# The feed-forward permutation as DMA copies, both halves of the columns in lockstep

## The diff under test

The matrix `twist` goes. SyncE instead copies the upper 64 partitions of each chunk of `xn` to the lower 64 of a buffer `turned`, and the lower to the upper, with two DMA copies per chunk and cycle; the signs move into the scalars c0 and c1, through a column `sign`. From the second cycle on, the two halves are in the same cycle, with their matrices interleaved. In the first cycle the global branch is spread between the first matrices of the block. The folding starts at the end of the first cycle and goes on in the second cycle and after the third. Eight small copies for block b (`sp_halves`) are issued after those of block a's feed-forward. Block e shares semaphores with block b. The buffer `turned` lies behind `h3`.

```diff
@@ -136,7 +136,9 @@
         for name in ("e_gate", "e_up"):
             sp.dma_start(k[name][:, :, :], dram[name].rearrange("e h d -> h e d")).then_inc(self.late_in, 16)
         sp.dma_start(k["e_down"][:, :, :], dram["e_down"].rearrange("(g e) d h -> (e d) g h", e=2)).then_inc(self.late_in, 16)
-        sp.wait_ge(self.made, self.TWIST_MADE)
+    def sp_halves(self, sp):
+        k = self.k
+        sp.wait_ge(self.made, self.IDENT_MADE)
         for half, whole in (("ident_h", "identb"), ("hide_q", "mask_q")):
             for j in range(2):
                 for h in range(2):
...
@@ -175,10 +178,6 @@
         pool.wait_ge(made, 1)
         pool.affine_select(out=k["row_of"][:, :, :], in_=k["row_of"][:, :, :], compare_op=ALU.not_equal, fill=1.0,
                            base=0, pattern=[[-1, TPC], [0, TW]], channel_multiplier=1).then_inc(made, 1)
-        for b, (source, sign) in enumerate(((64, 1.0), (96, -1.0), (0, -1.0), (32, 1.0))):
-            block_b = k["twist"][:, 32 * b:32 * b + 32]
-            pool.affine_select(out=block_b, in_=block_b, compare_op=ALU.not_equal, fill=sign,
-                               base=-source, pattern=[[-1, 32]], channel_multiplier=1)
         pool.affine_select(out=k["ident"][:, :], in_=k["ident"][:, :], compare_op=ALU.not_equal, fill=1.0,
                            base=0, pattern=[[-1, P]], channel_multiplier=1)
         pool.affine_select(out=k["identb"][:, :], in_=k["identb"][:, :], compare_op=ALU.not_equal, fill=1.0,
...
@@ -356,12 +356,8 @@
                 rows = slice(H3 * c, H3 * c + H3)
                 pe.matmul(ps[:, c, :], k["cn_w4"][rows, :], self.h3[rows, :], start=True, stop=True).then_inc(self.w4_done, 1)
 
-        def twist(c):
-            pe.matmul(ps[:, NC + c, :], k["twist"][:, :], chunk(xn, c), start=True, stop=True).then_inc(self.tw_done, 1)
-
         if self.first:
             pe.wait_ge(k["constants"].early_in, Constants.EARLY_IN)
-            pe.wait_ge(k["constants"].made, Constants.TWIST_MADE)
         for s in range(self.start, self.end):
             if s > self.start or not begun:
                 w1(s, 0)
@@ -370,55 +366,64 @@
                 for c in (2, 3):
                     self.norm.pe_spread(pe, self.ln, c, c)
             if s > self.start:
-                w3(s - 1, 1)
-            w2(s, 0)
-            if s > self.start:
-                w4(s - 1, 1)
-            twist(0)
-            twist(1)
-            if s == self.start and self.first:
-                pe.wait_ge(k["constants"].lora_in, Constants.LORA_IN)
-                for b, (name, a_t, b_m, _) in enumerate(lora_parts):
-                    for u in range(2):
-                        mm = pe.matmul(ps[:, self.LORA, P * b:P * b + P], k[a_t][:, u, :], k[b_m][:, u, :],
-                                       start=(u == 0), stop=(u == 1))
-                    mm.then_inc(self.bd_mm, 1)
-            w3(s, 0)
-            w1(s, 2)
-            w1(s, 3)
-            if s == self.start:
-                pe.wait_ge(self.summed, NC * self.use + NC)
-                for c in range(NC):
-                    mm = pe.matmul(ps[0:H2, self.GLOBAL, 0:1], k["gc_w1"][:, :], self.total[:, c:c + 1],
-                                   start=(c == 0), stop=(c == NC - 1))
-                mm.then_inc(self.g_mm, 1)
-            w4(s, 0)
-            if s == self.start:
-                if self.first:
+                w1(s, 2)
+                w2(s, 0)
+                w1(s, 3)
+                w3(s, 0)
+                w2(s, 1)
+                w4(s, 0)
+                w3(s, 1)
+                w4(s, 1)
+                if self.first and s == self.start + 1:
                     pe.wait_ge(self.bd_ready, 2)
                     for b, (name, _, _, w_t) in enumerate(lora_parts):
                         pe.matmul(ps[:, self.LORA, 2 * P + P * b:2 * P + P * b + P], k[w_t][:, :], k["bd"][name][:, :],
                                   start=True, stop=True, skip_group_check=True)
                         pe.matmul(ps[:, self.LORA, b:b + 1], k["bd"][name][:, :], k["b" + name + "1"][:, :],
                                   start=True, stop=True, skip_group_check=True).then_inc(self.w_mm, 1)
-                pe.wait_ge(self.g_act, 3 * self.use + 1)
-                pe.matmul(ps[0:H3, self.GLOBAL, 1:2], k["gc_w2"][:, :], self.g1[:, :], start=True, stop=True,
-                          skip_group_check=True).then_inc(self.g_mm, 1)
+                continue
+            w2(s, 0)
+            w1(s, 2)
+            pe.wait_ge(self.summed, NC * self.use + NC)
+            for c in range(NC):
+                mm = pe.matmul(ps[0:H2, self.GLOBAL, 0:1], k["gc_w1"][:, :], self.total[:, c:c + 1],
+                               start=(c == 0), stop=(c == NC - 1))
+            mm.then_inc(self.g_mm, 1)
+            w3(s, 0)
+            pe.wait_ge(self.g_act, 3 * self.use + 1)
+            pe.matmul(ps[0:H3, self.GLOBAL, 1:2], k["gc_w2"][:, :], self.g1[:, :], start=True, stop=True,
+                      skip_group_check=True).then_inc(self.g_mm, 1)
+            w1(s, 3)
+            pe.wait_ge(self.g_act, 3 * self.use + 2)
+            pe.matmul(ps[:, self.GLOBAL, 2:3], k["gc_w3"][:, :], self.g2[:, :], start=True, stop=True,
+                      skip_group_check=True).then_inc(self.g_mm, 1)
+            w4(s, 0)
             w2(s, 1)
-            if s == self.start:
-                pe.wait_ge(self.g_act, 3 * self.use + 2)
-                pe.matmul(ps[:, self.GLOBAL, 2:3], k["gc_w3"][:, :], self.g2[:, :], start=True, stop=True,
-                          skip_group_check=True).then_inc(self.g_mm, 1)
-                if self.first:
-                    pe.wait_ge(self.bias_ready, 2)
-                    pe.matmul(ps[:, self.LORA, 2:3], k["wproj1"][:, :], k["bias_v"][:, :], start=True, stop=True,
-                              skip_group_check=True).then_inc(self.w_mm, 1)
-                    pe.wait_ge(self.bias_ready, 3)
-                pe.wait_ge(self.g_act, 3 * self.use + 3)
-            twist(2)
-            twist(3)
-        w3(self.end - 1, 1)
-        w4(self.end - 1, 1)
+            w3(s, 1)
+            w4(s, 1)
+            if self.first:
+                pe.wait_ge(k["constants"].lora_in, Constants.LORA_IN)
+                pe.wait_ge(k["constants"].made, Constants.IDENT_MADE)
+                for b, (name, a_t, b_m, _) in enumerate(lora_parts):
+                    for u in range(2):
+                        mm = pe.matmul(ps[:, self.LORA, P * b:P * b + P], k[a_t][:, u, :], k[b_m][:, u, :],
+                                       start=(u == 0), stop=(u == 1))
+                    mm.then_inc(self.bd_mm, 1)
+        if self.first:
+            pe.wait_ge(self.bias_ready, 2)
+            pe.matmul(ps[:, self.LORA, 2:3], k["wproj1"][:, :], k["bias_v"][:, :], start=True, stop=True,
+                      skip_group_check=True).then_inc(self.w_mm, 1)
+
+    def sp(self, sp):
+        for s in range(self.start, self.end):
+            for c in range(NC):
+                if s > self.start:
+                    sp.wait_ge(self.updated, NC * (s - 1) + c + 1)
+                else:
+                    sp.wait_ge(self.norm.out, NC * self.ln + c + 1)
+                for a in range(2):
+                    sp.dma_start(chunk(self.turned[HALF * a:HALF * a + HALF, :], c),
+                                 chunk(self.xn[HALF - HALF * a:P - HALF * a, :], c)).then_inc(self.turned_in[c], 16)
 
     def act(self, act):
         nc, ps, k = self.nc, self.ps, self.k
@@ -454,32 +459,36 @@
             h1(s, 0)
             h1(s, 1)
             if s > self.start:
-                h3(s - 1, 1)
+                h1(s, 2)
+                h2(s, 0)
+                h1(s, 3)
+                h3(s, 0)
+                h2(s, 1)
+                th(s, 0)
+                th(s, 1)
+                h3(s, 1)
+                th(s, 2)
+                th(s, 3)
+                continue
             h2(s, 0)
-            if s > self.start:
-                th(s - 1, 2)
-                th(s - 1, 3)
+            h1(s, 2)
+            act.wait_ge(self.g_mm, 3 * self.use + 1)
+            nc.scalar.activation(self.g1[:, :], ps[0:H2, self.GLOBAL, 0:1], ACT.Gelu, bias=k["gc_b1"][:, 0:1],
+                                 scale=1.0 / N).then_inc(self.g_act, 1)
+            act.wait_ge(self.g_mm, 3 * self.use + 2)
+            nc.scalar.activation(self.g2[:, :], ps[0:H3, self.GLOBAL, 1:2], ACT.Gelu, bias=k["gc_b2"][:, 0:1])\
+                .then_inc(self.g_act, 1)
             h3(s, 0)
-            h1(s, 2)
+            act.wait_ge(self.g_mm, 3 * self.use + 3)
+            nc.scalar.activation(self.gt[:, :], ps[:, self.GLOBAL, 2:3], ACT.Tanh, bias=self.ghb3[:, 0:1], scale=0.5)\
+                .then_inc(self.g_act, 1)
             h1(s, 3)
-            if s == self.start:
-                act.wait_ge(self.g_mm, 3 * self.use + 1)
```

(120 more changed lines are left out.)

## The program it belongs to

```python
def coupled(x):                                     # x: (1, 2048, 128), layer-normed
    g  = x.mean(axis=1, keepdims=True)              # global branch: one column
    gf = sigmoid(gelu(gelu(g @ gc_w1 + gc_b1) @ gc_w2 + gc_b2) @ gc_w3 + gc_b3)
    out = x
    for _ in range(3):                              # cycles
        h = gelu(out @ cn_w1 + cn_b1)               # 128 -> 128
        h = gelu(h @ cn_w2 + cn_b2)                 # 128 -> 64
        h = gelu(h @ cn_w3 + cn_b3)                 # 64 -> 32
        tf = sigmoid(h @ cn_w4 + cn_b4)             # 32 -> 1
        coupling = 0.1 + adaptive_range * (0.7 * gf + 0.3 * tf - 0.5) * 2.0
        o_r, o_i, p_r, p_i = split(out, 4, axis=-1)
        out = out + coupling * concatenate([p_r, -p_i, -o_r, o_i], axis=-1)   # the permutation
    return out

x = x + 0.5 * coupled(layernorm(x))                 # block a
x = x + causal_attention(layernorm(x))              # block b
x = x + 0.5 * coupled(layernorm(x))                 # block c
x = x + 0.5 * experts(layernorm(x))                 # block d
x = x + lora_attention(layernorm(x))                # block e: q and v weights with a low-rank part
x = x + 0.5 * experts(layernorm(x))                 # block f
```

## Baseline

| | |
|---|---|
| time, median of 3 runs (range) | 1403.49 us (1400.11 to 1404.25) |
| profiled execution, its own time | 1402.42 us |
| its span | 1399.6 us |
| TensorE matmul busy | 1332.1 us (95%) |
| VectorE busy | 1162.5 us (83%) |
| ScalarE busy | 1054.4 us (75%) |
| mean granted TensorE clock | 0.972 of full speed |

### Its profile

One profiled execution on the slowest core, in us unless ns is written; L12 is line 12 of the kernel. 1 busy time (PEld: TensorE's weight loads), 2 busy tenths in 40 slices (PEclk: granted clock), 3 DMA queues, 4 the chain that ended last, 5 costly groups with the idle time before them and its releaser, 6 DMA issues.

```text
span 1399.6 us, 30111 instructions
## 1 busy us (share of the span) xinstructions
PE 1332.1 (95%) x11881; PEld 478.2 (34%) x11944; DVE 1162.5 (83%) x1531; ACT 1054.4 (75%) x2060; POOL 165.2 (12%) x446
## 2 busy tenths in 40 slices
PE   8988999999999999899899999999999999999989
PEld 4243333332333352534323333332333323323533
DVE  6657989999999265655899999999999999996454
ACT  3546887997999734423489999999999999998431
POOL 9124221111111100000200000000000000000000
PEclk9987999999999999999889999999999999999899
DMA  4033220300000000000412000000000000000000
GB/s 103 1 120 50 34 33 13 51 5 12 4 4 4 12 1 0 1 0 1 133 46 75 4 4 11 4 4 4 12 4 4 4 2 12 4 4 4 10 1 30
DMA packets 34684, 28.80 MB, mean 21 GB/s; under 512 B 15312, under 2 KB 31152, under 8 KB 34544
## 3 DMA queue, kind: packets, MB, share of 16 engines
q1 hardware_dynamic: 34544, 26.88, 8.2%
HBM read 17.03 MB, written 9.70 MB: 19 GB/s over the span
## 4 chain that ended last, share of the span: by engine, by line
PE 54%; DVE 39%; ACT 3%; issue 2%; DMA 1%; SPq 1%; POOL 0%; DVEq 0%; ACTq 0%
DVE m_blockmax L1390 34%; PE ps L1213 9%; PE ps L1268 8%; PE ps L1249 7%; PE ps L1272 6%; PE ps L587 3%; PE ps L598 3%; PE ps L588 2%; PE ps L249 2%; PE ps L331 2%; PE ps L236 1%; PE ps L360 1%; ACT m_prob L1363 1%; PE ps L242 1%; PE ps L1235 1%
## 5 line engine op out<-in xcount | busy, mean ns | idle before, releaser
L1390 DVE TENSOR_REDUCE m_blockmax<-ps 128x2 f32<-128x1024 f32 (+1 forms) x768 | 881.0, 1207 | 26.6 <-PE ps L1213 19.1
L1363 ACT ACTIVATE m_prob<-ps 128x512 f32<-128x512 f32 (+3 forms) x1664 | 846.0, 576 | 51.1 <-PE ps L1249 36.8
L1249 PE MATMUL ps<-m_q_max,m_k_all 64*128 64x512 bf16 (+3 forms) x1664 | 339.3, 369 | 0.6 <-ACT m_prob L1363 0.4
L1213 PE MATMUL ps<-m_k_all,m_q_all 64*128 64x512 bf16 (+3 forms) x1664 | 319.0, 382 | 20.8 <-DVE m_blockmax L1390 17.8
L1272 PE MATMUL ps<-m_prob,m_v_op 128*16 128x256 f32 x4096 | 321.0, 385 | 0.1
L1213 PEld LDWEIGHTS ps<-m_k_all,m_q_all 64*128 64x128 bf16 x1664 | 79.8, 93 | 346.2 <-DVE m_blockmax L1390 173.6
L1268 PE MATMUL ps<-m_prob,m_v_op 128*16 128x256 f32 (+3 forms) x2560 | 180.8, 355 | 1.6 <-ACT m_pv L1337 0.8
L1249 PEld LDWEIGHTS ps<-m_q_max,m_k_all 64*128 64x128 bf16 x1664 | 143.1, 94 | 90.7 <-ACT m_prob L1363 47.8
L1272 PEld LDWEIGHTS ps<-m_prob,m_v_op 128*16 128x16 f32 x4096 | 67.1, 94 | 134.0 <-issue 101.0
L1414 POOL CAST m_maxparts<-m_negmax 128x8 bf16<-128x8 f32 x64 | 14.1, 220 | 727.8 <-DVE m_negmax L1398 722.8
L697 ACT ACTIVATE m_prob<-ps 128x512 f32<-128x512 f32 x40 | 23.6, 594 | 72.3 <-PE ps L587 72.3
(11 more groups left out here) (222 smaller groups left out, 1046.8 us busy)
## 6 DMA issues: line engine op xcount, KB each, us to landing
ba_parts<-m_part SPq DMA_DIRECT2D x8, 384.0 KB, 2.7
ea_parts<-m_part SPq DMA_DIRECT2D x8, 384.0 KB, 2.6
m_k_all<-ea_parts SPq DMA_DIRECT2D x84, 32.0 KB
m_q_all<-ea_parts SPq DMA_DIRECT2D x84, 32.0 KB
m_k_all<-ba_parts SPq DMA_DIRECT2D x36, 64.0 KB
m_q_all<-ba_parts SPq DMA_DIRECT2D x36, 64.0 KB
ba_sums<-m_pv SPq DMA_DIRECT2D x128, 9.0 KB
ea_sums<-m_pv SPq DMA_DIRECT2D x128, 9.0 KB
```

Of the source, the lines that this page charges most:

```text
L1213: mm = pe.matmul(ps[:, MX + 2 * (u % 2) + j, 0:width], q_all[head, pair, q0:q0 + TW], k_all[head, pair, CW * kc:CW * kc + width], start=Tr ...
L1249: pe.matmul(ps[:, e % ST, q0:CW], k_all[head, pair, TW * i:TW * i + TW], q_max[m % 2][head, q0:CW], start=True, stop=True).then_inc(self.s ...
L1363: nc.scalar.activation(prob[:, (2 * t + j) % NP, q0:CW], ps[:, e % ST, q0:CW], ACT.Exp, scale=SCALE)\
L1390: nc.vector.tensor_reduce(blockmax[:, m % plan.AHEAD, qt, :, kc], ps[:, MX + 2 * (u % 2):MX + 2 * (u % 2) + 2, 0:width], AX.X, ALU.max)\
```

## A guess before measuring

The prediction took TensorE to bound both feed-forward blocks. From 1403.5 us it subtracted 9.5 us for the second block and 6 us for the first, giving 1388 us, range 1380 to 1399.

## Timing with the edit

Run time went down by 1.4%.

The changed kernel took 1382.61 us in the median (1379.58 to 1387.96) against 1403.87 us (1400.11 to 1405.85) on the same chip: a ratio of 0.9861, 95% interval 0.9821 to 0.9901. Timed twice more it gave 0.9872 (0.9838 to 0.9906) and 0.9847 (0.9805 to 0.9888). The profiled execution took 1379.58 us, span 1377.9 us. It is faster by about 1.4%; the forecast of 1388 us was 5 us too high.

A forecast was written before the change was run, and what follows sets the result against it.

The forecast's parts named there:

- TensorE sets the pace: Both feed-forward blocks: TensorE, busy 13.97 of 14.00 us in a steady cycle, is the limit; sign-and-swap matmuls take about 4.0 us.
- every matmul here is serial with the end: Feed-forward blocks: the attention blocks can't begin earlier, so matmul time there counts toward the end; not all 4 us come back.
- each cycle gain 1.8 us: Each of two later cycles in the second feed-forward block wins 1.8 us, at an estimated 12.2 us a cycle.
- 2 us of gaps: Steady cycle: with both halves in the same cycle, about 2 us of gaps remain beside about 10 us of matmuls.
- the earlier global branch: First cycle, second feed-forward block: with the global branch first, VectorE begins its chunk work about 3.5 us sooner.
- the end of the block: Second feed-forward block: a shorter lead of VectorE over the last update gives 2 to 2.5 us more.
- Its first copies did queue behind the constants: First feed-forward block: first copies queue on SyncE behind constants still being issued at 24 us, keeping SyncE until about 29 us.
- Later copies were to land unseen: Copies after the first ones have some 5 us before VectorE needs them, so they should cost nothing visible.
- The sum of 15.5 us: Whole kernel: about 9.5 us won in the second feed-forward block and about 6 us in the first.
- The way to the other side: Longer TensorE gaps lower the clock; one cycle per block at half clock adds 2 x 10 us, near 1409 us; slower 0.09.

## Looking back

### Why the number was right and its first reason was not

**The main cause.** The kernel became faster because the two feed-forward blocks became shorter: block a by 7.0 us and block c by 10.4 us (by 6.2 and 8.8 in a second pair of traces). A steady cycle fell from 13.96 to 12.11 us, and that took two things at once: the sign-and-swap matmuls off TensorE, and an order in which no matrix that is ready stands behind one that waits.

**The step that failed: "TensorE sets the pace", argued from its being busy 13.97 of 14.00 us in a steady cycle, with "every matmul here is serial with the end".** From this the forecast had each cycle gain 1.8 us because 4 us of matmuls leave TensorE. It named the lockstep of the halves only as what leaves 2 us of gaps, and gave it no price of its own. With the matmuls replaced by copies and nothing else changed, the kernel took 1.0009 of the time before, and a cycle 13.98 us with only 10.59 us of matmuls. TensorE was full, but what filled it stood in the idle time of another limit of the same length: the first matrices of each half waited for VectorE's update, 3.4 us a cycle in all, and the first half's fourth matrix waited behind those of the second, ready for 3.0 us. Moving that one fourth matrix ahead, and its two activations, with the halves still apart, took the cycle from 13.98 to 12.23 us.

The trace of before shows how near the second limit was. In its steady cycle TensorE's matmuls had hardly any idle time before a first matrix (0.02 us; over both blocks it was 4.2 us, nearly all of it at the start of the second cycle). But each first matrix began only 0.05 to 0.53 us behind VectorE's update of its chunk, here 0.05 us (544.08 + 0.69 against 544.82; LDWEIGHTS is the matmul's weight load). The second view is that line's matmuls and what ended the idle time before them:
```profile
544.08 0.69 DVE L501 TENSOR_TENSOR m_xn<-m_prob 128x512 f32<-128x512 f32 x1
...
544.82 0.30 PEld L331 LDWEIGHTS ps<-m_xn,m_cn_w 128*128 128x128 f32 x2 [0.69 <-DVE m_xn L501]
```
```profile
L331 PE MATMUL ps<-m_xn,m_cn_w x48: 592/592/1061, 14.5 to 559.3; 128*128 128x512 f32 x48
its engine sat idle before it (us, times) until:
  DVE m_xn L501: 4.2, 5
```

The Trainium skill, Perfetto Trace Analysis, section Identifying the Most-Contended Engine, says that the share of time in which matmuls run is not a good measure of how close TensorE is to its roofline. No run here measures the roofline; what this case shows is that a share of 13.94 in 13.96 us did not tell what less work for TensorE would be worth, since 3.3 us less of it alone were worth nothing. The Trainium skill, TensorE: Matmul & The Clock Gate, in its table of TensorE's figures, describes a queue that pulls weight loads ahead of matmuls in flight. The trace of before agrees: a weight load of the first matrix began at 549.35 us and its matmul at 549.76, while the sign-and-swap matmuls were still running.

**The other half of the pair.** With the new order and the matmuls kept, a cycle took 14.70 us, TensorE busy for 13.62: there it did set the pace. So the two limits, 14 us each, hid one another, and neither half of the change alone measured as a gain clear of noise (1.0009, and 0.9975 with an interval up to 1.0006).

**The terms of the sum.** The cycle was forecast at 12.2 us and took 12.11; that it came so close is in part luck, because the 2 us of gaps in it were an estimate without a row. Against a trace of before without low clock in block c, the second cycle began 2.6 us earlier in that block (3.5 had been forecast for the earlier global branch, and VectorE did begin 4.05 us earlier), the next cycle won 2.3 us (forecast 1.8), and the last cycle with the end of the block 4.0 us (forecast 1.8 and 2 to 2.5). That makes 8.8 us, and 10.4 against the trace with low clock, where 9.5 had been forecast. Block a was forecast to win about 6 us and won 7.0, and 5.8 if read by the time at which it ends. Its first copies did queue behind the constants (the row at 24.02 us, from which this was argued, shows small copies that the change itself moves back; the last constant's load was issued at 21.34 us in the changed kernel), and with them issued first block a took another 3.6 us less. Later copies were to land unseen. VectorE did wait for three of them in block c, 0.4 to 0.7 us each, but a cycle lost nothing by it: with twice as many issues and a wait of 1.82 us the second cycle took 12.12 us.

**What was left out.** The sum of 15.5 us misses the 21 us measured by some 5. In the first pair of traces those 5 us are block b, the attention between the two feed-forward blocks. The order of its work the change leaves alone, and in all traces it lies between 439.8 and 450.5 us whatever the kernel. But over all runs the kernel before took 1391.6 to 1409.3 us, 1402.7 in the mean of 68, and the changed one 1374.3 to 1390.2, 1383.4 in the mean of 12, at the same mean granted clock of 0.97. The means differ by 19 us, against 17.4 and 15.0 us in blocks a and c of the two pairs of traces. So the sum was about right for the two blocks; where the rest of 2 to 4 us lies no trace shows.

**The way to the other side** was named as a lower clock after longer gaps. It happened in part. With the copies alone the granted clock was 0.71 and 0.66 in the stretches beside the one full-speed cycle of block c, and block c took 58.9 us. In the changed kernel block c ran at full clock throughout, but block a, which had full clock before, did not: behind a wait of 1.66 us for VectorE the clock was 0.72 from 34 to 40 us. Over the three traces block a spent 3 to 7 us at the low clock, far less than the whole cycle that the forecast had priced.

### What to carry to other kernels

An engine that is busy all the time isn't shown to be the only limit: look whether its instructions begin just behind what another engine delivers, and ask whether the same work, without the part to be removed, would still wait in the same order. In engines that run in program order, put what is ready ahead of what waits; here one matrix moved was worth 1.75 us a cycle. And when two limits are equally long, test the parts of a change together before they are dropped one by one as useless.

### What the runs showed of the hardware

Taking matmuls off TensorE went with a lower clock where they had filled a gap: with the copies alone, 11.76 us that hold most of a wait of 4.26 us without a matmul had a granted clock of 0.71. With the matmuls in place the wait there was 1.66 us, and the clock 0.89 over 15 us in one trace and full in the other. In the changed kernel, where TensorE waited at most 1.1 us at a time in the three cycles of block c, it was 1.00. The copies of 128 KB from SBUF to SBUF landed 2.3 us after issue in the median, and their issue took SyncE about 0.6 us apiece. The start of block b, the same instructions in every kernel, ran at a granted clock between 0.54 and 0.73 over 25 us from one trace to the next; that difference is 4.8 us at full clock, and the two traces of before with these clocks differ by 5.0 us in block b.
